# Queries and keys packed two heads to 32 partitions, with masked copies of the keys

**Trace summary.** One profiled execution on the slowest core, in us unless ns is written; L12 is line 12 of the kernel. 1 busy time (PEld: TensorE's weight loads), 2 busy tenths in 40 slices (PEclk: granted clock), 3 DMA queues, 4 the chain that ended last, 5 costly groups with the idle time before them and its releaser, 6 DMA issues.

```text
span 714.3 us, 12209 instructions
## 1 busy us (share of the span) xinstructions
PE 649.0 (91%) x3716; PEld 501.9 (70%) x3717; DVE 344.7 (48%) x1055; ACT 178.7 (25%) x440; POOL 167.7 (23%) x252
## 2 busy tenths in 40 slices
PE   4648999999999999999976399999999999999995
PEld 4537788888888888888843266666766666766663
DVE  0131467776878787877776033333333333333331
ACT  0101232333323333233221022222222222222221
POOL 0000012043242424241435012111112211112211
PEclk9865699999999999999975599999999999999998
DMA  7694000000000000000499411111111121111111
GB/s 260 186 272 127 2 11 11 11 22 20 20 15 15 20 18 22 10 25 16 128 235 260 90 24 23 28 22 22 22 22 28 22 28 22 22 22 28 22 22 11
DMA packets 38482, 39.00 MB, mean 55 GB/s; under 512 B 5048, under 2 KB 34107, under 8 KB 38332
## 3 DMA queue, kind: packets, MB, share of 16 engines
q1 hardware_dynamic: 24388, 23.39, 12.3%
q0 software_dynamic: 7744, 6.40, 6.3%
q10 hardware_dynamic: 6328, 8.94, 4.8%
HBM read 25.60 MB, written 13.08 MB: 54 GB/s over the span
## 4 chain that ended last, share of the span: by engine, by line
PE 86%; DMA 5%; DVE 3%; ACTq 2%; issue 2%; POOL 1%; ACT 1%; SPq 0%; POOLq 0%; DVEq 0%
PE ps L543 27%; PE ps L559 10%; PE ps L337 7%; PE ps L378 6%; PE ps L430 6%; PE ps L387 4%; PE ps L449 4%; PE ps L358 3%; PE ps L550 3%; PE ps L366 3%; PE ps L344 2%; ACTq L66 2%; PE ps L439 1%; PE ps L537 1%; DMA xs<-xin,slots 1%
## 5 line engine op out<-in xcount | busy, mean ns | idle before, releaser
L543 PE MATMUL ps<-w,xT 96*128 x576 | 214.0, 494 | 5.7 <-issue 5.1
L1199 DVE TENSOR_SCALAR ubuf<-ps 128x384 f32<-128x384 f32 x72 | 40.1, 558 | 201.6 <-PE ps L543 201.6
L543 PEld LDWEIGHTS ps<-w,xT 96*128 96x128 f32 x576 | 100.0, 192 | 50.8 <-issue 12.8
L833 POOL DMA_INDIRECT acc<-yout,idx x36 | 56.2, 1561 | 242.3 <-DVE yout L1215 124.5
L559 PEld LDWEIGHTS ps<-wdn,hT 128*128 128x128 f32 x432 | 74.2, 190 | 19.7 <-issue 0.9
L559 PE MATMUL ps<-wdn,hT 128*128 x432 | 82.2, 326 | 0.7 <-ACT hT L723 0.7
L719 ACT ACTIVATE gbuf<-ps 128x384 f32<-128x384 f32 x72 | 35.3, 490 | 152.1 <-PE ps L543 152.1
L378 PE MATMUL ps<-w13s,x2T 96*114 96x192 f32 x240 | 61.1, 348 | 0.0
L430 PE MATMUL ps<-w13s,x2T 96*114 96x384 f32 (+1 forms) x136 | 57.6, 552 | 0.0
L387 PEld LDWEIGHTS ps<-va,w 114*114 114x114 f32 x384 | 54.9, 188 | 1.4 <-issue 1.2
L337 PEld LDWEIGHTS ps<-w,wdn 128*128 128x128 f32 x384 | 48.4, 207 | 6.0 <-ACT w L626 6.0
(11 more groups left out here) (160 smaller groups left out, 871.0 us busy)
## 6 DMA issues: line engine op xcount, KB each, us to landing
w<-in_w ACTq DMA_DIRECT2D x8, 576.0 KB, 12.2
w<-in_w SPq DMA_DIRECT2D x8, 576.0 KB, 14.4
xs<-filler SPq DMA_DIRECT2D x8, 485.0 KB, 5.7
xin<-xs SPq DMA_DIRECT2D x37, 97.0 KB, 1.9
wdn<-in_w ACTq DMA_DIRECT2D x4, 576.0 KB, 13.5
wdn<-in_w SPq DMA_DIRECT2D x4, 576.0 KB, 15.0
w<-in_patches SPq DMA_DIRECT2D x1, 1344.0 KB, 9.1
acc<-h SPq DMA_DIRECT2D x15, 85.5 KB
```

Of the source, the lines that this page charges most:

```text
L543: last = mm(ps[:, 2 * up + half, 0:HALF], xT[s][:, c, :], w13[0:DC, e, at:at + HALF], start=(c == 0), stop=(c == 1))
L833: pool.indirect_dma_start(acc[:, :], bass.IndirectOffsetOnAxis(idx[s][:, 0:1], 0), yout[s][:, :], None, compute_op=ALU.add).then_inc(y_out ...
L1199: V.tensor_scalar(ubuf[half][:, :], ps[:, 2 + half, 0:HALF], -LIMIT, LIMIT, ALU.max, ALU.min)\
```

**Old kernel.**

| | us |
|---|---|
| time, median of 3 runs | 711.63 (710.06 to 712.19) |
| span of the profiled execution (its own time beside the above) | 714.3 |
| TensorE matmul busy (PE) | 649.0 (91%) |
| TensorE weight load busy (PEld) | 501.9 (70%) |
| VectorE busy (DVE) | 344.7 (48%) |
| ScalarE busy (ACT) | 178.7 (25%) |
| GpSimd busy (POOL) | 167.7 (23%) |

**Reference program.**

```python
h = concat([tok(x), txt], axis=1)                       # 16 x 114 x 192
z = layernorm(h)
gates = softmax(z @ gate_w.T)                           # 8 experts
delta = einsum('bner,erk,bne->bnk', einsum('bnd,edr->bner', z, lora_a), lora_b, gates)
qkv = z @ qkv_w.T + qkv_b + delta                       # q, k, v of 12 heads x 16
attn = softmax(q @ k.T * 16 ** -0.5)
h = h + (attn @ v) @ proj_w.T + proj_b
y = layernorm(h)
h = h + shared_expert(y) + sum over the two chosen experts of weight * expert(y)
```

**Modification.** Two heads now share 32 partitions. Eight heads form one group of 128 partitions, the last four a half group of 64. The query tail and the key tail are projected together, by one pair of matmuls, so that the projections are six matmuls in place of twelve. VectorE writes every key group twice, with one head of each pair masked to zero in each copy; a matmul of 32 query partitions against both copies side by side (228 columns) gives the scores of two heads. The eight heads take four such wide matmuls, the last four heads four narrow ones of 114 columns. On TensorE all scores are made early in the step, with the values between the wide and the narrow ones; the second input of the shared expert moves ahead of the first transposes of probabilities.

```diff
             def qk(n, s):
                 pe.wait_ge(hgT_done, n + 1)
-                for off0, b, done in ((QOFF, 1, q_ps), (KOFF, 2, k_ps)):
-                    for g in range(NG):
-                        cols = slice(off0 + g * P, off0 + (g + 1) * P)
-                        for c in range(2):
-                            last = mm(bank(b)[:, g * N:(g + 1) * N], wa_sb[:, c, cols], xT1[s][:, c, :],
-                                      start=(c == 0), stop=(c == 1))
-                    last.then_inc(done, 1)
+                for col, b, at in ((QCOL, 1, 0), (TCOL, 1, N), (KCOL, 2, 0)):
+                    for c in range(2):
+                        last = mm(bank(b)[:, at:at + N], wa_sb[:, c, col:col + P], xT1[s][:, c, :],
+                                  start=(c == 0), stop=(c == 1))
+                    if col != QCOL:
+                        last.then_inc((q_ps, k_ps)[b - 1], 1)
...
-            def scores(n, s, half):
-                if half == 0:
-                    pe.wait_ge(q_done, n + 1)
-                    pe.wait_ge(k_done, n + 1)
-                elif not (isinstance(n, int) and n == 0):
+            def scores(n, s):
+                pe.wait_ge(q_done, n + 1)
+                pe.wait_ge(k_done, 2 * n + 2)
+                if not (isinstance(n, int) and n == 0):
                     pe.wait_ge(h2_done, n)
-                for g in range(NG):
-
-                    for j in (2 * half, 2 * half + 1):
-                        at = slice(32 * j, 32 * j + HD)
-                        last = mm(bank(j)[0:N, g * N:(g + 1) * N], qT[s][at, g * N:(g + 1) * N],
-                                  kT[s][at, g * N:(g + 1) * N], start=True, stop=True)
-                last.then_inc(s_ps, 1)
+                for j in range(NJ):
+                    at = slice(32 * j, 32 * j + 32)
+                    last = mm(bank(j)[0:N, 0:2 * N], qT[s][at, 0:N], kT[s][at, 0, :, :].rearrange("p a n -> p (a n)"),
+                              start=True, stop=True)
+                last.then_inc(s8_ps, 1)
+
+            def last_scores(n, s):
+
+                pe.wait_ge(s8_ps, n + 1)
+                for a in range(2):
+                    for g in range(2):
+                        at, j = slice(32 * g, 32 * g + 32), 2 * g + a
+                        last = mm(bank(j)[0:N, 2 * N:3 * N], qT[s][at, N:2 * N], kT[s][at, 1, a, :], start=True, stop=True)
+                        if a == 1:
+                            last.then_inc(s_ps, 1)
...
                     transpose_x2(n - 1, z)
-                scores(n, s, 0)
+                scores(n, s)
                 if ranked is not None:
                     pe.wait_ge(rank_copied, ranked)
                 values(n, s)
+                last_scores(n, s)
                 if before:
                     pe.wait_ge(x2T_done, n)
                     shared_in(n - 1, z, 0, 0)
-                scores(n, s, 1)
+                pe.wait_ge(v_done, n + 1)
+                if before:
+                    shared_in(n - 1, z, 0, 1)
                 transpose_p(n, s, 0)
-                pe.wait_ge(v_done, n + 1)
-                if before:
-                    shared_in(n - 1, z, 0, 1)
+                if before:
                     pe.wait_ge(act_done, 2 * n - 1)
                     pe.wait_ge(gs_done, 2 * n - 1)
...
-            def qk_bias(n, s, b):
-                dst, done_ps, done = ((qT, q_ps, q_done), (kT, k_ps, k_done))[b - 1]
-                dve.wait_ge(done_ps, n + 1)
-                V.tensor_tensor(dst[s].rearrange("p (g m) -> p g m", g=NG),
-                                bank(b)[:, 0:NG * N].rearrange("p (g m) -> p g m", g=NG),
-                                bqk_sb[:, (b - 1) * NG:b * NG].unsqueeze(2).broadcast_to([P, NG, N]),
-                                ALU.add).then_inc(done, 1)
+            def q_bias(n, s):
+                dve.wait_ge(q_ps, n + 1)
+                V.tensor_tensor(qT[s].rearrange("p (g m) -> p g m", g=2),
+                                bank(1)[:, 0:2 * N].rearrange("p (g m) -> p g m", g=2),
+                                bqk_sb[:, 0:2].unsqueeze(2).broadcast_to([P, 2, N]), ALU.add).then_inc(q_done, 1)
+
+            def k_part(n, s, c, src, rows_, bias):
+
+                k = rows_.stop - rows_.start
+                V.scalar_tensor_tensor(kT[s][0:k, c, :, :], src.unsqueeze(1).broadcast_to([k, 2, N]),
+                                       bqk_sb[rows_, bias:bias + 1],
+                                       bqk_sb[rows_, 3:5].unsqueeze(2).broadcast_to([k, 2, N]),
+                                       ALU.add, ALU.mult).then_inc(k_done, 1)
+
+            def k_tail(n, s):
+                dve.wait_ge(q_ps, n + 1)
+                k_part(n, s, 1, bank(1)[P // 2:P, N:2 * N], slice(P // 2, P), 1)
+
+            def k_bias(n, s):
+                dve.wait_ge(k_ps, n + 1)
+                k_part(n, s, 0, bank(2)[:, 0:N], slice(0, P), 2)
...
                     second_choice(pick)
                 if after:
-                    qk_bias(n + 1, z, 1)
+                    q_bias(n + 1, z)
+                    k_tail(n + 1, z)
                 norm2(n, s)
                 if after:
-                    qk_bias(n + 1, z, 2)
+                    k_bias(n + 1, z)
...
-    def heads_apart(m):
-
-        out = np.zeros((m.shape[0], LOFF), f32)
-        for part in range(2):
-            to = out[:, part * QG:(part + 1) * QG].reshape(-1, NG, NJ, 32)
-            to[:, :, :, 0:HD] = m[:, part * D:(part + 1) * D].reshape(-1, NG, NJ, HD)
-        out[:, VOFF:] = m[:, 2 * D:]
-        return out
+    def packed(m):
+
+        q, k, v = m[:, 0:D], m[:, D:2 * D], m[:, 2 * D:]
+        return np.concatenate([q[:, 0:P], q[:, P:], k[:, P:], k[:, 0:P], v], axis=1)
...
-    bias = heads_apart(a["L0_attn_qkv_b"][None])[0]
-    bqk = bias[0:VOFF].reshape(2 * NG, P).T
+    bias = packed(a["L0_attn_qkv_b"][None])[0]
+    of_head = np.arange(P) // HD % 2
+    bqk = np.stack([*bias[0:VOFF].reshape(3, P), of_head == 0, of_head == 1], axis=1).astype(f32)
```

More of the change, by code:

```diff
@@ L25 @@
 SCALE = HD ** -0.5
-QG = NG * 128
-QOFF, KOFF, VOFF, LOFF = 0, QG, 2 * QG, 2 * QG + D
+QCOL, TCOL, KCOL, VOFF, LOFF = 0, 128, 256, 384, 384 + D
 NLG = E * R + E
@@ L99, in program @@
         probT = [lend(0, N, H * N) for _ in range(2)]
-        qT = [lend(0, P, NG * N) for _ in range(2)]
-        kT = [lend(0, P, NG * N) for _ in range(2)]
+        qT = [lend(0, P, 2 * N) for _ in range(2)]
+        kT = [lend(0, P, 4 * N).rearrange("p (c a n) -> p c a n", c=2, a=2) for _ in range(2)]
         patch_sb = lend(0, P, 6 * B * NPATCH).rearrange("p (k m) -> p k m", k=6)
@@ L109, in program @@
         ow_sb = sb("ow_sb", [DC + 1, 2, D])
-        bqk_sb = sb("bqk_sb", [P, 2 * NG])
+        bqk_sb = sb("bqk_sb", [P, 5])
         bv_sb = sb("bv_sb", [N, D])
@@ L167, in program @@
         xT_ps, lora_ps, hgT_ps, q_ps, k_ps, v_ps = (sem(x) for x in ("xT_ps", "lora_ps", "hgT_ps", "q_ps", "k_ps", "v_ps"))
+        s8_ps = sem("s8_ps")
         s_ps, pT_ps, pv_ps, oT_ps, proj_ps = (sem(x) for x in ("s_ps", "pT_ps", "pv_ps", "oT_ps", "proj_ps"))
@@ L385, in weigh_v @@
                             transpose_x(n + 1, 1 - s)
-                    head = NJ * (a % NG) + a // NG
+                    head = 2 * (a // NG) + a % NG if a % NG < 2 else 8 + a // NG
                     last = mm(bank(0)[0:N, head * VW:(head + 1) * VW], probT[s][:, a * N:(a + 1) * N],
@@ L466, in step @@
                     shared_in(n - 1, z, 0, 0)
-                scores(n, s, 1)
-                transpose_p(n, s, 0)
                 pe.wait_ge(v_done, n + 1)
@@ L471, in step @@
                     shared_in(n - 1, z, 0, 1)
+                transpose_p(n, s, 0)
+                if before:
                     pe.wait_ge(act_done, 2 * n - 1)
@@ L1119, in _ @@
             gated(0, 0)
-            qk_bias(0, 0, 1)
-            qk_bias(0, 0, 2)
+            q_bias(0, 0)
+            k_tail(0, 0)
+            k_bias(0, 0)
             step(0, 0, False, True, 48, None, None, None, None)
@@ L1259 @@
     small = np.concatenate([a["L0_tok_proj_b"], a["L0_tok_cls_token"].reshape(D), pos[0]])[None]
-    def heads_apart(m):
-        out = np.zeros((m.shape[0], LOFF), f32)
-        for part in range(2):
-            to = out[:, part * QG:(part + 1) * QG].reshape(-1, NG, NJ, 32)
-            to[:, :, :, 0:HD] = m[:, part * D:(part + 1) * D].reshape(-1, NG, NJ, HD)
-        out[:, VOFF:] = m[:, 2 * D:]
-        return out
+    def packed(m):
+        q, k, v = m[:, 0:D], m[:, D:2 * D], m[:, 2 * D:]
+        return np.concatenate([q[:, 0:P], q[:, P:], k[:, P:], k[:, 0:P], v], axis=1)
     wa = np.zeros((2 * P, NWA), f32)
-    wa[0:D, 0:LOFF] = heads_apart(a["L0_attn_qkv_w"].T)
-    wa[D:, 0:LOFF] = heads_apart(a["L0_attn_lora_b"].reshape(E * R, 3 * D))
+    wa[0:D, 0:LOFF] = packed(a["L0_attn_qkv_w"].T)
+    wa[D:, 0:LOFF] = packed(a["L0_attn_lora_b"].reshape(E * R, 3 * D))
```

**Forecast.** TensorE looked like the bound in attention, but each step is also a ring through VectorE. Fourteen steady steps at +0.25 us give +3.5 us, a smaller weight load up to 1 us back: 714 us, range 703 to 721.

**Outcome.** New time over old: 1.0131, so slower.

The changed kernel takes 722.32 us, median of 4 runs (718.82 to 724.79); the kernel before takes 711.80 us (710.06 to 712.19). The ratio is 1.0131, 95% interval 1.0088 to 1.0174: slower, clear of the noise and by less than 2%.

What follows compares the result with a forecast made beforehand.

Steps and rivals of the forecast that it cites:

- a ring through TensorE and VectorE: Attention stage: each step also runs through VectorE, so TensorE's savings, some 1.8 us a step, would not all arrive.
- the sum for one step of the ring: Steady attention step: scores 0.7 us sooner, softmax 1.0 us more behind them, so softmax starts 0.25 us later.
- 0.7 us saved ahead of the scores: Residual to scores: of 1.47 us saved in projections only 0.7 arrives, scores at about 250.25 instead of 250.97.
- VectorE's chain ahead of the scores: From query bias to keys ready: three operations of an estimated 0.40 us each and the norm, 1.57 us.
- The softmax later after the scores: First softmax starts 1.9 us after the scores instead of 0.91, behind wide scores, values and three narrow matmuls: 1.0 us more.
- Shorter projections bring only part of their time: Query and key projections halve, 1.47 us less, but VectorE, behind the router's small operations, lets only 0.7 us through.
- Everything behind the softmax unchanged: From softmax to product VectorE works nearly without a gap; TensorE's savings there become waits for values' bias and transposed probabilities.
- From the step to the whole: Fourteen steady steps at +0.25 us give +3.5 us; the expert stage is untouched.
- a smaller load: Start of the kernel: a smaller load of weights may give back up to 1 us.
- The way to the other side: VectorE's small gaps absorb the later softmax; fourteen steps give back 5 to 7 us, about 705 us; chance of faster 0.35.

Runs made afterwards that it cites:

- scores in two places: Changed kernel, packing kept, but half the score matmuls moved back after the shared expert's first input and first transposes ahead of its second: 730.61 us, ratio 1.0294.

**Why the prediction was right in its sign and too small in its size.**

The prediction was 714 us, 0.3% slower, with a range up to 721; measured were 722.32 us, 1.3% slower. The main cause of the loss is that each step is a ring through TensorE and VectorE, and that between the residual and the start of the first softmax the change lengthened it by 0.86 us on average (from 5.10 and 5.39 us to 6.21 and 5.99 in the two kinds of step), although TensorE's projections in it became 1.34 us shorter. Two additions of equal size, 0.69 us a step each, can be taken out one by one: the values now stand between the wide and the narrow scores, which holds the first softmax back, and VectorE has a third operation ahead of the scores, for the key tail. With the values moved behind all scores the kernel took 714.3 us, without the key tail's operation 713.7 us, and with both 700.6 us, 7 us below the kernel before on the same chip. (The kernels without that operation leave out the keys of the last four heads, so they price it and cannot be used.)

An account of a steady step, pieced together from these kernels and one more, in us: 0.84 of the 1.34 would arrive if nothing else changed (so much the kernel before gained when half of each projection was left out); VectorE's new chain ahead of the scores takes 0.50 of that back; the values hold the softmax by 0.69; the packed scores themselves hold it by another 0.51 (with the values out of the way it starts 1.42 us after the scores, against 0.91 before); and 0.06 is lost behind the softmax. Together this is the 0.92 that a step grew by.

**The step that failed** is the sum for one step of the ring: 0.7 us saved ahead of the scores, 1.0 us lost behind them, 0.25 us in all. Its mechanism was right and its three sizes were too favourable, by 0.15 to 0.2 us each:

- **The sum was built on one kind of step.** The prediction read one step, in which the scores stood 4.48 us after the residual, and gave all fourteen steady steps its gain of 0.7 us. In the other kind there are no ranking matmuls ahead of the scores, and these stood only 4.19 us after it. There the prediction's own chain, 1.57 us from the start of the query bias at 229.49 and 0.1 us to hand over, gives scores at 231.16 in place of 231.47, a gain of 0.3 us. The mean of both kinds would have been 0.5 us.
- **VectorE's chain ahead of the scores was too short.** Predicted was that keys are ready after three operations of 0.40 us and a norm of 0.37, 1.57 us in all. It is right that this chain sets the start of the scores, which begin 0.05 and 0.10 us behind it. But from the start of the query bias to the end of the last key operation it took 1.78 us (252.01 to 253.79): the two masked key operations take 0.46 us each, and none of the four begins before the one ahead has ended. With both of these the scores began 0.60 us sooner in the kind of step that was read and 0.09 us in the other, 0.35 us on average in place of 0.7.
- **The softmax later after the scores.** Predicted were 1.9 us instead of 0.91, measured 2.11 us in both kinds of step: 1.20 us more, not 1.0. Nearly all of this lies in the narrow scores: from their start to the softmax it was 0.69 us, where 0.4 us and 0.1 us to hand over had been estimated.

The other parts of the prediction:

- **Shorter projections bring only part of their time.** Predicted was that VectorE, late by the router's small operations, would let 0.7 us of 1.47 through. Right in kind: in the kernel before, with half of each projection left out and nothing else changed, 2.93 us became 1.59 us and the kernel fell by 13.7 us (707.75 to 694.04), 0.84 us a step by its timeline.
- **The key tail's operation costs more than its duration.** Leaving it out gave back 0.69 us for an operation of 0.46 us: the next operations then start 0.08 us before the one ahead ends (246.49 behind an operation that ends at 246.57), where with it they start 0.03 us after. That fits a rule of the Trainium skill, "VectorE: DVE Perf Modes", section "Two Vector instructions with no wait between them": an operation whose inputs start in another group of 32 partitions than the last inputs from that memory waits until all earlier ones have finished. The key tail reads partitions 64 to 127 and its neighbours start at 0; by that rule it and the two behind it are held, and the trace agrees with 0.03 us of gap in place of 0.08 us of overlap. No run here moved the tail to other partitions, so that part is argued, not shown.
- **Everything behind the softmax unchanged.** Right for the product, to 0.01 us (7.01 and 7.01; 6.56 and 6.57 us). But TensorE's savings there did not all become idle waits, as predicted. With the transposes put back ahead of the wait for the values' bias, that wait of 0.62 us vanished and an undisturbed step was 0.25 us shorter, because TensorE came sooner to turning the product; two falls of the granted clock, 1.7 us each, hid this in the time (722.87 us).
- **From the step to the whole.** The steady stretch lost 0.92 us a step against the predicted 0.25. In the profiled executions fourteen steps lost 12.8 us; the first step gained 2.7 us and the first residual came 1.1 us earlier (up to 1 us had been allowed for a smaller load). That leaves 9.0 us at the last residual, and 10.5 us between the medians.
- **The way to the other side**, that small gaps of VectorE would take up the later softmax, did not occur: from the first softmax to the next residual it took 14.17 us, against 14.11 before, so the delay passed on in full.

The steady steps (two undisturbed steps divided by two) against the time less that of the kernel before on the same chip:

| kernel | step, us | 15 times the difference to before | measured difference |
|---|---|---|---|
| before | 19.36 | | |
| changed | 20.28 | +13.8 | +10.5 |
| changed, values behind all scores | 19.59 | +3.5 | +4.6 |
| changed, no key tail | 19.56 | +3.0 | +4.1 |
| changed, both | 18.87 | -7.3 | -7.2 |
| before, half of the projections left out | 18.52 | -12.6 | -13.7 |
| changed, first transposes put back | 20.03 | +10.0 | +13.2 |
| changed, scores in two places | 20.03 | +10.0 | +21.0 |

The last two stand off the line because of falls of the granted clock that the steady steps leave out: two of 1.7 us in the profiled execution of the one, and in that of the other 8.2 us in three steps between 120 and 320 us and a fourth fall behind them.

**What to carry to other kernels.**

TensorE was busy 39.97 of every 40 us in the steady stage of the kernel before, and even so only 0.84 us of a saving of 1.34 us in its work arrived: follow one buffer around the whole step (here scores, softmax, residual, norm, keys, scores) and add up who holds it, in every kind of step that the loop has, before pricing a saving. When matmuls are merged or moved together, ask when the first result that another engine waits for is handed over, and put nothing else in front of it. A layout that costs an engine further up the same ring one more operation has to pay for it at full price or more (here 0.69 us for 0.46), not at the share by which that engine is busy.

**What the runs showed of the hardware that was not expected.**

- Matmuls on different groups of 32 rows ran side by side so fully that it counted how many share a group, not how many there are: four of 228 columns on four groups took 0.66 us, two on two groups 0.64 us; four of 114 columns on two groups 0.66 us, two on one group 0.65 us.
- A TensorE that is less busy can lose its clock in the middle of a stage. In the kernel before the granted clock was 1.00 in every stretch from 100 to 340 us. With the scores in two places TensorE was busy 2.93 of 4.00 us from 190 to 194 us and then ran at 0.50, the 1.2 GHz level, from 196 to 204 us. "TensorE: Matmul & The Clock Gate", Part 1, of the Trainium skill says that the clock is gated by how busy the engine has lately been; the trace agrees in direction. But the same waits, of 0.84 us at most, stood in every step, and most were not followed by a fall: between 120 and 320 us this kernel's profile shows three, that with the transposes put back two, that with the values behind all scores one, and the others none. Each cost its step 1.4 to 4.8 us. What picks out the steps is open.
- One operation of VectorE that starts at another partition than its neighbours took more from the chain than its own duration: 0.69 us for 0.46 us.
